# Halo buffer by channel part, earlier first border copies, unrolled bands and seven convolution banks

## What was changed

The halo buffer in `area` becomes four regions, one for each chunk of 24 channels, and the scratch tiles of the steps are placed so that region 0 holds only tiles that no store reads. The copies of chunk 0 wait for V alone and are issued in the last step of the band before; chunks 1 to 3 wait for the stores of the tiles in their regions, and stores count on eight semaphores in place of two. The bands are written out one after the other, without a loop. The convolution uses seven PSUM banks, the seventh being bank 3, and begins the halo parts one group later.

```diff
+PART = CHUNK * NB
+REGION = PART * (WROWS + 1)
+STORES = 8
...
         def over_bands(eng, body):
-            with eng.Fori(0, PLAIN - 1) as band:
-                body(band, False, False)
-            body(PLAIN - 1, False, True)
-            body(PLAIN, True, None)
+            for band in range(PLAIN + 1):
+                body(band, band == PLAIN, None if band == PLAIN else band == PLAIN - 1)
...
-        CONV_BANKS = 4, 5, 6, 7, 0, 1
-        OPEN = 4
+        CONV_BANKS = 4, 5, 6, 7, 0, 1, 3
+        OPEN = 5
...
-        def copy_borders(eng, w, wrap):
-
-            for k in range(2):
-                eng.wait_ge(s_st[k], 16 * UN // 2)
-            for c0 in range(0, C, CHUNK):
-                for to, of, parts, down, side in halo_copies(w):
...
+        def copy_borders(eng, w, chunk, wrap):
+
+            if chunk == 0:
+                eng.wait_ge(s_ve, units_of(wrap))
+            for stored in ((), (9, 10), (11, 12, 13, 14), (15,))[chunk]:
+                eng.wait_ge(s_st[stored % STORES], 16 * UN // STORES)
+            for to, of, parts, down, side in halo_copies(w):
...
@@ SyncE
             sp.wait_ge(s_setup_done, 1)
+            copy_borders(sp, 0, 0, False)
...
-                sp.wait_ge(s_ve, units_of(wrap))
-                copy_borders(sp, 0, wrap)
+                for chunk in range(1, C // CHUNK):
+                    copy_borders(sp, 0, chunk, wrap)
                 sp.wait_ge(s_arrived, 4)
...
+                    if nxt is not None and n == last_step(nxt) - 1:
+                        copy_borders(sp, 0, 0, nxt)
                     if store is not None:
                         sp.wait_ge(s_ob, store + 1)
@@ TensorE
                     if g == 3:
                         pe.wait_ge(s_o16, UN)
-                    if g >= 6:
-                        pe.wait_ge(s_ce, g - 5)
+                    if g == 6:
+                        pe.wait_ge(s_qk0_e, 1)
+                    if g >= 7:
+                        pe.wait_ge(s_ce, g - 6)
...
@@ ScalarE
+            copy_borders(act, 1, 0, False)
+
             def body(band, wrap, nxt):
-                act.wait_ge(s_ve, units_of(wrap))
-                copy_borders(act, 1, wrap)
+                for chunk in range(1, C // CHUNK):
+                    copy_borders(act, 1, chunk, wrap)
 
                 act.wait_ge(s_qk0, 1)
                 copy(q_s, ps[0:C, qk_bank(0), :], SCALE)
                 store_k(qk_bank(0) + 1).then_inc(s_qk0_e, 1)
...
                         store_values(u, bank, nxt)
+                    if nxt is not None and n == last_step(nxt) - 1:
+                        copy_borders(act, 1, 0, nxt)
```

More of the change, by code:

```diff
@@ L37 @@
 PAD = 32
-AREA, KEPT = 9792, 5680
+AREA, KEPT = 10040, 5680
 KEY_RUNS = ((1, 2, 6, 2, 4), (0, 0, 2, 2, 8), (0, 0, 2, 0, 2), (1, 2, 6, 0, 2), (0, 6, 8, 0, 8), (1, 2, 6, 4, 8))
@@ L78, in build @@
         table = sb("table", [128, 4, HEADS, 64])
-        stats = sb("stats", [128, 3, 12, 6])
+        stats = sb("stats", [128, 12, 6])
         meanvar = sb("meanvar", [128, 3, 12, 2])
@@ L108, in build, with region, flat_tile @@
         q_s = keep(512)[0:C, :]
[L110 to L113, removed]
+        def region(k, last=None):
+            a = k * REGION
+            b = AREA if last else a + REGION
+            return cutter(area[:, a:b], b - a)
+        def flat_tile(cut):
+            return cut(4 * C).rearrange("p (t c) -> p t c", t=4)
+        cut = region(0)
         p_s = cut(768).rearrange("p (a h j m) -> p a h j m", a=2, h=HEADS, j=2)
@@ L116, in build @@
         o_s = cut(384).rearrange("p (j c) -> p j c", j=4)
+        rowmax, rden = cut(12), cut(12)
+        cut = region(1)
+        xn = [flat_tile(cut) for _ in range(XN_RING - 1)]
+        xn.append(flat_tile(keep))
+        t_slots = {k: flat_tile(cut) for k in (2, 3)}
+        cut = region(2)
+        t_slots |= {k: flat_tile(cut) for k in (4, 5, 6)}
+        y16 = [cut(768, F16).rearrange("p (j n) -> p j n", j=3)]
+        cut = region(3, True)
+        t_slots |= {k: flat_tile(cut) for k in (0, 1)}
+        t_ring = [t_slots[k] for k in range(T_RING)]
+        y16.append(cut(768, F16).rearrange("p (j n) -> p j n", j=3))
         ht = [cut(256, F16)[0:C, :] for _ in range(2)]
-        y16 = [cut(768, F16).rearrange("p (j n) -> p j n", j=3) for _ in range(2)]
         z8 = [cut(384, F8).rearrange("p (j n) -> p j n", j=3) for _ in range(2)]
         o16 = cut(192, F16).rearrange("p (t c) -> p t c", t=4)
-        rowmax, rden = cut(12), cut(12)
-        tc = cut(384).rearrange("p (t c) -> p t c", t=4)
+        tc = flat_tile(cut)
         zt_s = cut(512)[0:C + 1, :]
@@ L126, in build @@
               for h in h16]
-        at = [(XN_RING - 1 + T_RING) * 4 * C]
+        at = [2 * REGION]
         def early(n):
@@ L186, in build @@
             "z16", "z8", "ffn2", "o16", "o16_biased", "out_ready"))
-        s_st = [sem(f"s_stored{k}") for k in range(2)]
-        counted = range(s_zt_row.num, s_st[1].num + 1)
+        s_st = [sem(f"s_stored{k}") for k in range(STORES)]
+        counted = range(s_zt_row.num, s_st[-1].num + 1)
         block = ctx.enter_context(nc.Block())
         def over_bands(eng, body):
-            with eng.Fori(0, PLAIN - 1) as band:
-                body(band, False, False)
-            body(PLAIN - 1, False, True)
-            body(PLAIN, True, None)
+            for band in range(PLAIN + 1):
+                body(band, band == PLAIN, None if band == PLAIN else band == PLAIN - 1)
         def meet(eng, name):
@@ L301, in border_copies, with copy @@
             return 20 if wrap else 14
-        def copy_borders(eng, w, wrap):
-            for k in range(2):
-                eng.wait_ge(s_st[k], 16 * UN // 2)
-            for c0 in range(0, C, CHUNK):
-                for to, of, parts, down, side in halo_copies(w):
[L310 to L316, removed]
+        def copy_borders(eng, w, chunk, wrap):
[4 more added lines that the diff above has]
+            for to, of, parts, down, side in halo_copies(w):
+                def copy(row, source, rows):
+                    eng.dma_start(view(area, REGION * chunk + PART * row, parts, (PART, rows), (1, PART), at=to),
+                                  view(v_own, PAD + ROW * source + PART * chunk + side, parts, (ROW, rows), (1, PART), at=of)
+                                  ).then_inc(s_halo[chunk], 16)
+                copy(0, 1 + down, WROWS if wrap and down == 1 else rows_of(wrap))
+                if wrap and down == 1:
+                    copy(WROWS, 0, 1)
         def conv_tile(n):
@@ L324, in _ @@
         def _(sp):
-            for k in range(2):
-                sp.sem_inc(s_st[k], 16 * UN // 2)
+            for k in range(STORES):
+                sp.sem_inc(s_st[k], 16 * UN // STORES)
             def flat(t):
@@ L380, in body @@
                             done = load - T_RING
-                            sp.wait_ge(s_st[done % 2], 16 * (done // 2 + 1))
+                            sp.wait_ge(s_st[done % STORES], 16 * (done // STORES + 1))
                         sp.dma_start(flat(t_ring[load % T_RING]), xw[band * UN + load]).then_inc(s_xres[load % 2], 16)
@@ L389, in body @@
                         loaded += 1
+                    if nxt is not None and n == last_step(nxt) - 1:
+                        copy_borders(sp, 0, 0, nxt)
                     if store is not None:
                         sp.wait_ge(s_ob, store + 1)
-                        sp.dma_start(out[band * UN + store], flat(t_ring[store % T_RING])).then_inc(s_st[store % 2], 16)
+                        sp.dma_start(out[band * UN + store], flat(t_ring[store % T_RING])).then_inc(s_st[store % STORES], 16)
             over_bands(sp, body)
-            for k in range(2):
-                sp.wait_ge(s_st[k], 16 * UN // 2)
+            for k in range(STORES):
+                sp.wait_ge(s_st[k], 16 * UN // STORES)
         @block.tensor
@@ L511, in out_of @@
                 def out_of(g, k, w):
-                    return ps[64 * w:64 * w + 64, CONV_BANKS[g % 6], nb * k:nb * k + nb].rearrange(
+                    return ps[64 * w:64 * w + 64, CONV_BANKS[g % 7], nb * k:nb * k + nb].rearrange(
                         "p (r b) -> p r b", b=NB)
@@ L533, in from_halo @@
                             last = mm(out_of(g, k, w), conv_halo[64 * w:64 * w + 64, c0 + k, :],
-                                      view(area, NB * (c0 + k), 64, (ROW, rows), (1, NB), at=64 * w), start=False,
+                                      view(area, REGION * ((c0 + k) // CHUNK) + NB * ((c0 + k) % CHUNK), 64, (PART, rows), (1, NB), at=64 * w),
+                                      start=False,
                                       stop=(k == n - 1))
@@ L835, in measure @@
                     for t in range(n):
-                        last = v.bn_stats(stats[:, k, a + t, :], src[:, t, :])
+                        last = v.bn_stats(stats[:, a + t, :], src[:, t, :])
                 last.then_inc(link_sem, 1)
@@ L839, in measure @@
```

(4 more changed lines are left out.)

## The computation

```python
def _L0_conv_ref(x, Wv, bv, Wqk, bqk, Wm1, bm1, Wm2, bm2, Wdw, bdw, Wp, bp):
    V = _conv1x1(x, Wv, bv)
    QK = _conv1x1(x, Wqk, bqk)
    ...
    attn = jax.nn.softmax(attn.reshape(-1, HEADS, N, N), axis=-1)   # 8x8 windows, shifted by 4
    out = jnp.einsum('bhnm,bhmd->bnhd', attn, v).reshape(-1, N, C)
    ...
    Vp = jnp.pad(V, ((0, 0), (0, 0), (2, 2), (2, 2)), mode='reflect')
    conv = lax.conv_general_dilated(Vp, Wdw, (1, 1), 'VALID', feature_group_count=C, ...)  # 5x5, depthwise
    conv = conv + bdw[None, :, None, None]
    return _conv1x1(conv + out, Wp, bp)

# x: (4, 96, 256, 256) float32
x = x + _L0_conv_ref(_ln_c(x), ...)
t = _to_tokens(x)
t = t + _L0_ffn_ref(_ln_t(t), W1, b1, W2, b2)
```

## Where the time went without the edit

| what | us or share |
|---|---|
| time, median of 3 runs (lowest to highest) | 960.84 (960.55 to 962.6) |
| the profiled execution, its own time | 962.68 |
| its span, slowest of 8 cores | 960.9 |
| TensorE matmul / weight load busy | 82% / 64% |
| VectorE, ScalarE, GpSimd busy | 71%, 63%, 59% |
| ScalarE idle before the q and k store of a band, 4 times | 119.8 in all, 38.4 the longest |
| TensorE idle before a halo part until a border copy landed, 8 times | 27.4 in all, 7.9 the longest |
| VectorE idle until a halo part ended, 55 times | 129.2 in all, 17.5 the longest |

### Profiler output for the unedited kernel

One profiled execution on the slowest core, in us unless ns is written; L12 is line 12 of the kernel. 1 busy time (PEld: TensorE's weight loads), 2 busy tenths in 40 slices (PEclk: granted clock), 3 DMA queues, 4 the chain that ended last, 5 costly groups with the idle time before them and its releaser, 6 DMA issues. The chain is left out here.

```text
span 960.9 us, 34745 instructions; the slowest of 8 cores (945.6 to 960.9 us)
## 1 busy us (share of the span) xinstructions
PE 790.8 (82%) x13931; PEld 614.1 (64%) x13931; DVE 683.1 (71%) x2384; ACT 609.9 (63%) x1265; POOL 571.1 (59%) x506
## 2 busy tenths in 40 slices
PE   6578889999866888999875988999877777799984
PEld 4457666777655766777654866677655665577762
DVE  4461579999970468999981468999985134578886
ACT  3571378888670177989772067898867005688874
POOL 3230157888870047888882045888886002579997
PEclk9779999999997989999988979999979897889996
DMA  6875211222214421122113321122222520001111
GB/s 169 225 234 124 78 50 37 60 68 69 68 35 105 79 72 52 52 60 68 60 50 90 81 75 52 52 68 60 68 68 64 122 52 18 27 27 52 52 51 50
DMA packets 49316, 70.62 MB, mean 73 GB/s; under 512 B 7360, under 2 KB 46984, under 8 KB 49152
## 3 DMA queue, kind: packets, MB, share of 16 engines
q1 hardware_dynamic: 43681, 61.26, 23.1%
q10 hardware_dynamic: 5472, 7.11, 3.0%
HBM read 41.55 MB, written 12.58 MB: 56 GB/s over the span
## 5 line engine op out<-in xcount | busy, mean ns | idle before, releaser
L678 ACT ACTIVATE kept<-ps 64x256 f32<-64x256 f32 (+3 forms) x384 | 187.9, 489 | 204.1 <-issue 119.8
L678 ACT ACTIVATE area<-ps 128x384 f32<-128x384 f32 (+4 forms) x450 | 221.7, 552 | 100.2 <-PE ps L668 51.6
L1030 POOL TENSOR_TENSOR small<-small,power 128x4 f32<-128x4 f32 (+4 forms) x98 | 136.6, 1394 | 75.7 <-DVE small L845 73.5
L1062 POOL TENSOR_TENSOR area<-area 128x768 f32<-128x768 f32 x64 | 94.1, 1470 | 90.1 <-DVE area L967 89.8
L931 DVE COPY v_own<-ps 128x476 f32<-128x476 f32 (+2 forms) x58 | 37.9, 657 | 129.2 <-PE ps L533 129.2
L1015 DVE TENSOR_SCALAR area<-area,cols 128x512 f16<-128x512 f16 x192 | 112.7, 638 | 2.7 <-ACT area L678 2.3
L1086 POOL CAST area<-area 128x1536 fp8e5<-128x1536 f16 x64 | 96.5, 1508 | 27.2 <-DVE area L1015 27.1
L960 DVE TENSOR_TENSOR area<-ps,table 128x384 f32<-128x384 f32 x144 | 66.1, 504 | 57.3 <-PE ps L497 54.6
L412 PE MATMUL ps<-wv_s,win 97*64 97x96 f32 x1428 | 84.8, 267 | 23.6 <-ACT win L678 20.3
L589 PEld LDWEIGHTS ps<-kept,area 128*64 128x64 f32 x1536 | 69.0, 144 | 43.1 <-issue 39.2
L412 PEld LDWEIGHTS ps<-wv_s,win 97*64 97x64 f32 x1428 | 70.7, 150 | 39.3 <-issue 28.1
(11 more groups left out here) (84 smaller groups left out, 1616.4 us busy)
## 6 DMA issues: line engine op xcount, KB each, us to landing
kept<-in_xr SPq DMA_DIRECT2D x93, 192.0 KB, 2.9
area<-in_xw SPq DMA_DIRECT2D x64, 192.0 KB, 2.6
out<-area SPq DMA_DIRECT2D x64, 192.0 KB, 1.9
conv_own<-in_own SPq DMA_DIRECT2D x16, 384.0 KB, 7.4
area<-v_own SPq DMA_DIRECT2D x40, 102.0 KB
area<-v_own ACTq DMA_DIRECT2D x40, 102.0 KB
conv_halo<-in_halo SPq DMA_DIRECT2D x16, 192.0 KB, 8.3
area<-v_own SPq DMA_DIRECT2D x60, 25.5 KB
```

Of the source, the lines that this page charges most:

```text
L678: return nc.scalar.activation(o, i, ACT.Copy, scale=scale)
L1030: gp.tensor_tensor(small[:, k, 2, lo:hi], small[:, k, 1, lo:hi], power[:, lo:hi], ALU.pow).then_inc(s_rl, 1)
L1062: gp.tensor_tensor(pp, pp, rowmax.unsqueeze(2).broadcast_to([128, 12, 64]), ALU.subtract).then_inc(s_sub, 1)
```

## Timing with the edit

New time over old: 1.068, so slower.

The kernel became slower: 1027.01 us (median of 4 runs, 1025.47 to 1029.59) against 961.72 us for the kernel before, a ratio of 1.068 with a 95% interval from 1.065 to 1.071. That is 65.3 us more, where the prediction had 52.

What follows compares the result with a forecast made beforehand. The prediction took TensorE's convolution stage, held by ScalarE's late q and k store, as the bound; losses of 13 + 9 + 9 + 21 = 52 us on 960.8 gave 1013 us, 8 in 10 between 1002 and 1024.

Steps and rivals of the forecast that it cites:

- this wait and its place: Convolution, each band: TensorE's seventh own part waits for ScalarE's first q and k store, behind all border copies.
- 13 + 9 + 9 + 21 = 52 us: Four convolution stages: predicted losses of first, second, third and wrap band, added to 960.8 us.
- The first band, 13 us predicted: First band's convolution: seventh own part starts at 100.1 instead of 89.43 us, stage ends near 121.5, 13 us later.
- slow restart of TensorE: After the wait for the store, TensorE's first parts run slowly, costing 1 to 2 us.
- Bands 2 and 3, 9 us each predicted: Second and third bands' convolution: 13 us lost, about 4.5 given back by earlier copies, 9 us lost in each.
- gives back about 4.5 us of the 13: Second and third bands: ScalarE starts copies when V is stored, 512.5 instead of 517.24 us, recovering about 4.5 us.
- a short copy that the prediction counted: Second and third bands: ScalarE has one short copy between its border copy issues.
- The wrap band, 21 us predicted: Wrap band's convolution: store ends at 782.7 us as before, stage ends near 810.5 instead of 789.7, 21 us later.
- The way to the other side: If the store preceded the seventh own part: about 5 us gained in each later band, some 946 us; faster 0.04.

## Review

### Why the prediction had the cause right and the size too small

**The main cause.** TensorE's seventh own part of the convolution uses PSUM bank 3, which holds the band's first k until ScalarE stores it, and ScalarE does so only after it has issued all its border copies. The wait before that part held up everything behind it in TensorE's program: TensorE stood still for 74.5 us in the four bands, and the work left after the store grew from 5.4 to 7.8 us a band to 21.5 to 27.2 us. Three runs show it. With the seventh bank alone put into the kernel before, and the rest of the change left out, the time was 1030.58 us; with that bank taken out of the changed kernel, which leaves six, 958.81 us; with it kept, but ScalarE's store moved ahead of most of its copies, 958.35 us. The changed kernel takes 1027.01 us and the kernel before 961.72. The prediction named this wait and its place; that held. Its sum of the four bands' losses, 13 + 9 + 9 + 21 = 52 us, was too small: the stages lost 62.0 us and the whole kernel 65.3.

**The first band, 13 us predicted, 15.1 measured.** The prediction modelled the new stage and compared it with one core of the kernel before. On that core ScalarE issued its copies in 22.0 us and the stage ran on for 8.0 us after the store; on average over the eight cores these were 24.0 and 5.8 us. The earlier the store, the more of the stage is left behind it and the smaller the loss looks. The remainder after the store in the changed kernel, predicted as about 21.5 us with a slow restart of TensorE, was 21.6 us.

**Bands 2 and 3, 9 us each predicted, 13.5 and 12.4 measured.** This is the step that failed most: that the earlier start of the copies "gives back about 4.5 us of the 13". The start was indeed 5.4 and 4.7 us earlier than before. But from first to last issue ScalarE took 27.2 and 27.1 us in place of 24.4 and 23.9. Of these 2.9 and 3.3 us, 0.3 and 0.6 are longer gaps between issues, among them a short copy that the prediction counted; the rest is slower issuing, which it did not. So q and k were stored only 2.5 and 1.4 us earlier. The 13 itself, the loss before anything is given back, was too small as well: the work after the store grew by 16.0 and 13.8 us. The differences give 13.5 and 12.4.

The kernel before with the seventh bank alone, which has no early start, gives a second reading: its stages lost 15.8 and 12.7 us in these bands, so the early start gave back 2.3 and 0.3 us. These two bands hold 7.9 of the 13 us that were missing, the first band 2.1. Why the issues are slower there, and not in the first band (23.4 us for the same 28), stayed open; with six banks in the changed kernel they are slower too (27.1 and 26.7 us), so the pause of TensorE does not cause it.

**The wrap band, 21 us predicted, 21.0 measured.** Here ScalarE issued straight after V in both kernels, and nothing was to be given back. That the number fits so closely is partly luck. The remainder after the store was predicted to grow from 7.0 us, read on one core, to 27.8; on average over the cores it grew from 5.4 to 27.2, so by 1.0 us more, and the store came 0.8 us earlier, which the prediction did not have.

**The steps, no loss predicted, 2.9 us measured.** The prediction gave no term for them. The three runs named above show 2 to 4 us here as well (726.4 to 728.2 against 724.3, each from one execution), the one with the seventh bank alone among them, so neither layout nor unrolling has to be its cause. It stays open.

**The way to the other side, "some 946 us".** Without the wait the time was 958 to 959 us, so this was too hopeful. It counted about 5 us in each of three later bands, but the wrap band's copies already started straight after V and had no such start to gain: its stage took 45.1 us with six banks and 45.6 before. In bands 2 and 3 the early copies moved other work back. ScalarE issued them ahead of a short copy that frees another bank, and on the slowest core TensorE waited 3.57 us for that in band 2; SyncE issued its last copy 1.0 us later after V than before. The stages of bands 2 and 3 were 37.0 and 36.7 us with six banks, and 37.3 and 38.4 before. With the store out of the way, seven banks made the four stages some 5 us shorter in sum than six (146 against 151 us), but the kernel's time was the same (958.35 and 958.81 us).

### What to carry to other kernels

A bank or buffer is free only when its last reader has run. Before a bank or slot is added to a ring, look where the instruction that releases it stands in its engine's program, and what stands in front of it: here 28 DMA issues did (40 in the wrap band), and moving four short copies ahead of three quarters of them was worth 69 us (from 1027.01 to 958.35). Where an engine both issues DMAs and frees something that others wait for, as ScalarE does here, put the freeing instruction first. When a loss is sized from a trace, read the same rows on every core, since one core's fast and slow pieces cancel in its own total and not in a forecast: here one core's rows put the first band's loss at 13 us, and eight cores at 15.1.

### What the runs showed of the hardware

**Issuing alone took 24 us.** On the slowest core of the changed kernel, the 28 copies of the first band took 24.24 us to issue on ScalarE's queue and 24.07 us on SyncE's at the same time, 0.73 us each in the median, with single ones of up to 1.55 and 1.69 us. In these 24 us the 16 DMA engines were busy for a share of 0.59 on average. "DMA: Bandwidth & Descriptors" of the Trainium skill (section "Issuing engines are not separate DMA queues") says that the time to initiate a DMA on the sequencer is "usually small relative to the DMA itself". In this case the issuing was not small: it filled 24 us, and it is what ScalarE's store waited for. Whether issues were held up by the transfers or by the other queue, no run shows.

**ScalarE's copies run beside its issues.** In the run with ScalarE's q and k store moved forward, its timeline shows the pieces overlapping:

```profile
302.64 0.58 ACT L704 ACTIVATE kept<-ps 96x512 f32<-96x512 f32 x1
303.12 0.90 ACTq L331 DMA_DIRECT2D area<-v_own  x1
303.24 0.98 ACT L704 ACTIVATE kept<-ps 32x512 f32<-32x512 f32 x2
304.05 0.64 ACTq L331 DMA_DIRECT2D area<-v_own  x1
```

Here the copy from 303.24 to 304.22 runs beside two issues. So the early store delayed the copies by little, where 2 us were expected: on average over the eight cores the issues of a band took at most 0.6 us longer than in the changed kernel. That is part of why the stages were shorter than forecast.

**The restart after the pause.** The stretches of the first band in the changed kernel, after the first halo part (columns: stretch, its length, busy time and instructions of PE, PEld, DVE, ACT and POOL, granted clock, DMA share, GB/s):

```profile
88.10:104.20 16.10, 0.00 (x1) 0.01 (x1) 0.64 (x1) 1.94 (x4) 0.00 (x0) 0.61 0.53 125
104.20:109.00 4.80, 4.80 (x82) 4.54 (x84) 0.65 (x1) 0.00 (x0) 0.00 (x0) 0.53 0.02 4
109.20:120.00 10.80, 10.80 (x312) 10.01 (x310) 3.27 (x5) 0.00 (x0) 0.00 (x0) 1.00 0.01 3
```

During the pause the granted clock fell (0.61 on average), and the first three parts after it ran at about half (0.53), the lower level of 1.2 GHz; then it was 1.00. "TensorE: Matmul & The Clock Gate" of the Trainium skill (section "Part 1: The HAM clock gate") says that the clock has these two levels and no others between; the trace agrees, with parts of 1.86 us at the one and 1.05 at the other. The three parts took 4.99 us (104.20 to 109.19) where the next three take 2.94 us, so 2 us of the time after the store are slow restart. Little of this is loss against the kernel before, which restarted slowly too: on its slowest core TensorE waited 3.01 us for a border copy in the first band, and its next parts ran at a granted clock of 0.51 (84.90 to 88.40) and took 1.84 us each. Averaged over the eight cores, the own and halo parts of all four bands kept TensorE busy for 120.9 us in the changed kernel and 119.3 in the one before.
